# Two outputs of the last-but-one piece of an MLP moved behind the last group, and other PSUM banks for the last piece

### Which function is being tuned?

```python
e = jnp.stack([tbl_f[ids[:, f]] for f in range(40)], axis=1)   # 1024 x 40 x 16
for k in (k0, k1, k2):                                         # k: 128 x H x 40
    x = jnp.einsum('bhd,bmd,ohm->bod', x, x0, k)               # x starts as x0 = e
    outputs.append(jnp.sum(x, axis=-1))
z = jnp.concatenate(outputs, axis=1)                           # 1024 x 384
h = jnp.concatenate([z, dense_ctx], axis=1)
h = jnp.maximum(h @ W_top1 + b_top1, 0.0)                      # 1024 x 512
h = jnp.maximum(h @ W_top2 + b_top2, 0.0)                      # 1024 x 256
y = h @ W_top3
```

### Which lines change?

The sixth and seventh output of the fourth piece (numbers 26 and 27 of 0 to 34) leave the steps of the last group. The sixth now comes behind the four `dense_begin` and ahead of the last G, the seventh between the last G and z3, on PE as on ACT. Since bank pP is now in use there, the last piece's outputs take the banks pX1, Y1, Y3, Y0, Y2, Y4, pP in place of pX1, pP, Y1, Y3, Y0, Y2, Y4, and their waits for DVE's folds follow.

```diff
-DENSE_AT = [5 * n for n in range(DENSE_FIRST)] + [66 + 4 * n for n in range(BESIDE - DENSE_FIRST)]
+
+LATE = 2
+DENSE_AT = ([5 * n for n in range(DENSE_FIRST)]
+            + [66 + 4 * n for n in range(BESIDE - LATE - DENSE_FIRST)])
...
             w = PIECES[-1][1] - PIECES[-1][0]
-            return (pX1, pP, Y[1], Y[3], Y[0], Y[2], Y[4])[n - BESIDE][:, 0:w]
+            return (pX1, Y[1], Y[3], Y[0], Y[2], Y[4], pP)[n - BESIDE][:, 0:w]
...
             all_tiles(act, tile)
-            for t in range(TILE_CHUNKS - 2, TILE_CHUNKS):
-                copy_G((TILES - 1) * TILE_CHUNKS + t, TILES - 1, t)
+            copy_G(ALL_CHUNKS - 2, TILES - 1, TILE_CHUNKS - 2)
+            activate(BESIDE - 2)
+            copy_G(ALL_CHUNKS - 1, TILES - 1, TILE_CHUNKS - 1)
+            activate(BESIDE - 1)
             copy_z2(TILES - 1)
             copy_z3(TILES - 1, pG)
...
                 if k == 0:
                     pe.wait_ge(z1_ready, ALL_GROUPS)
-                if k == 1:
-                    pe.wait_ge(mlp_act, BESIDE)
-                if k > 1:
-                    pe.wait_ge(stt_done, STTS * (ALL_CHUNKS - 1) + BANK_M * (k - 1))
+                else:
+                    pe.wait_ge(stt_done, STTS * (ALL_CHUNKS - 1) + BANK_M * k)
...
             for n in range(4):
                 dense_begin(BESIDE + n)
+            dense_output(BESIDE - 2)
             make_G(K, TILES - 1, TILE_CHUNKS - 1)
+            dense_output(BESIDE - 1)
             for m in range(M):
                 z3_part(TILES - 1, m, pG)
```

### Where does the old version spend its time?

The page is one execution under the profiler, slowest core; times in us unless marked ns, Lnnn a source line. Parts: engine busy times, 40 slices in busy tenths (PEclk is TensorE's granted clock), DMA queues, the critical chain, the costliest instruction groups (busy, mean ns, idle before and its releaser), DMA issues.

```text
span 1392.7 us, 26056 instructions
## 1 busy us (share of the span) xinstructions
PE 1333.9 (96%) x5620; PEld 988.4 (71%) x5620; DVE 1062.2 (76%) x2978; ACT 811.8 (58%) x2805; POOL 1017.8 (73%) x870
## 2 busy tenths in 40 slices
PE   1889999999999999999999999999999999999998
PEld 1566777777677776777677776777777777777677
DVE  2578888888788888888787888887788887666563
ACT  1456666666566666666666666666666665555462
POOL 7788888787788778787787787878778786643341
PEclk9999999999999999999999999999999999999998
DMA  6531222222222222222222222222222222120000
GB/s 168 190 98 46 64 65 68 69 51 63 61 47 56 65 67 59 55 65 58 45 61 67 67 53 59 60 49 54 66 67 60 53 65 49 45 59 8 3 2 1
DMA packets 132158, 83.72 MB, mean 60 GB/s; under 512 B 93871, under 2 KB 99247, under 8 KB 131776
## 3 DMA queue, kind: packets, MB, share of 16 engines
q1 hardware_dynamic: 121792, 79.89, 21.2%
q0 software_dynamic: 10240, 2.64, 2.4%
HBM read 75.91 MB, written 3.94 MB: 57 GB/s over the span
## 4 chain that ended last, share of the span: by engine, by line
PE 87%; POOL 4%; DVE 3%; issue 3%; DMA 1%; ACT 1%; DVEq 0%; SPq 0%; POOLq 0%; ACTq 0%
PE Y L696 20%; PE Y L697 19%; PE Y L698 19%; PE pX L604 13%; PE pG L616 5%; PE pP L628 4%; POOL rows L311 3%; DVE acc L426 2%; DVE prod L390 1%; PE pP L674 1%; PE pG L628 1%; PE pG L592 1%; POOL acc L344 1%; PE pP L669 1%; PE pP L668 1%
## 5 line engine op out<-in xcount | busy, mean ns | idle before, releaser
L538 ACT ACTIVATE scaled<-Y,eT 128x128 f32<-128x128 f32 x2560 | 728.8, 370 | 522.1 <-PE Y L698 494.2
L426 DVE SCALAR_TENSOR_TENSOR acc<-Y,eT,acc 128x128 f32<-128x128 f32 x2560 | 715.2, 342 | 258.0 <-PE Y L698 238.2
L696 PE MATMUL Y<-k1H,xH 128*128 128x512 f32 x1280 | 637.5, 498 | 21.3 <-DVE acc L426 14.5
L344 POOL TENSOR_TENSOR acc<-acc,scaled 128x512 f32<-128x512 f32 x384 | 502.5, 1308 | 96.4 <-ACT scaled L538 81.0
L697 PE MATMUL Y<-k1L,xH 128*128 128x512 f32 x1280 | 507.3, 396 | 0.0
L698 PE MATMUL Y<-k1H,xL 128*128 128x512 f32 x1280 | 507.0, 396 | 0.0
L311 POOL DMA_INDIRECT rows<-in_table,idx x300 | 314.6, 1049 | 48.6 <-issue 18.9
L696 PEld LDWEIGHTS Y<-k1H,xH 128*128 128x128 f32 x1280 | 242.2, 189 | 127.0 <-issue 54.0
L340 POOL TENSOR_TENSOR acc<-scaled 128x512 f32<-128x512 f32 x128 | 166.7, 1302 | 192.4 <-ACT scaled L538 191.9
L697 PEld LDWEIGHTS Y<-k1L,xH 128*128 128x128 f32 x1280 | 243.4, 190 | 90.0 <-issue 52.8
L698 PEld LDWEIGHTS Y<-k1H,xL 128*128 128x128 f32 x1280 | 241.1, 188 | 57.3
(11 more groups left out here) (69 smaller groups left out, 294.7 us busy)
## 6 DMA issues: line engine op xcount, KB each, us to landing
prod<-e SPq DMA_DIRECT2D x224, 240.0 KB
eRep<-e SPq DMA_DIRECT2D x32, 240.0 KB
rows<-in_table,idx POOLq DMA_INDIRECT x300
eBlk<-eT SPq DMA_DIRECT2D x256, 10.0 KB
e<-rows SPq DMA_DIRECT2D x192, 20.0 KB
G<-in_k SPq DMA_DIRECT2D x1, 2560.0 KB, 11.2
mixed<-e SPq DMA_DIRECT2D x32, 80.0 KB
k<-in_k SPq DMA_DIRECT2D x1, 2560.0 KB
```

The lines of the kernel that those rows point to most:

```text
L344: pool.tensor_tensor(total, total, scaled[:, i, :], ALU.add).then_inc(add_done, 1)
L426: dve.scalar_tensor_tensor(total, Y[s % RING][:, q * H:(q + 1) * H], eT[:, g % 2, c, m:m + 1], total, ALU.mult, ALU.add).then_inc(stt_done, 1)
L538: o = act.activation(scaled[:, a, q * H:(q + 1) * H], Y[s % RING][:, q * H:(q + 1) * H], ACT.Copy, scale=eT[:, g % 2, c, m:m + 1])
L696: pe.matmul(y_, xH[:, half, x], k1H[:, w], start=True, stop=False)
```

### How fast was the old version?

| | before |
|---|---|
| median of 3 runs (lowest, highest) | 1392.04 us (1391.23, 1396.07) |
| profiled execution: time, span | 1394.51 us, 1392.7 us |
| busy: PE, DVE, GpSimd, ACT | 1333.9, 1062.2, 1017.8, 811.8 us |
| idle of ACT before its scaling of Y banks | 522.1 us, of it 494.2 us for PE |
| granted clock of TensorE, mean | 0.991 |

### What was predicted before the run?

The prediction took TensorE (PE) to bound the kernel in the last tile's last group. Its terms, -0.89 - 0.53 + 0.1 = -1.3 us with the clock at zero, took 1392.0 to 1390.6 us, range 1387.2 to 1392.6.

### Faster or slower?

Run time stayed within half a per cent, down by 0.19%.

| | before | after |
|---|---|---|
| median (lowest, highest), 22 runs each | 1391.6 us (1388.51, 1396.09) | 1389.35 us (1385.86, 1392.0) |
| ratio after/before, 95% interval | | 0.9981 (0.9972 to 0.999) |
| profiled execution: time, span | 1394.51, 1392.7 us | 1391.13, 1389.3 us |
| granted clock of TensorE, mean, of that execution | 0.991 | 0.993 |
| busy: PE, DVE, GpSimd, ACT | 1333.9, 1062.2, 1017.8, 811.8 us | 1331.7, 1063.2, 1020.9, 814.2 us |

The kernel became faster by 0.19%, some 2.6 us by the ratio (1.4 to 3.9), 2.25 us between the two medians, where 1.3 were forecast.

What follows compares the result with a forecast made beforehand.

Steps and rivals of the forecast that it cites:

- the clock: Last z3: 80 matmuls took 12.04 us, 8.9 at full pace; filling the gaps might save some 3 us; entered as zero.
- The two outputs cost 0.89 and 0.53 us of the chain.: Last group of the last tile: the sixth and seventh output take 0.89 and 0.53 us, pushing back every later Y bank.
- DVE waits for PE ahead of its last fold of the chunk before the last, and can start earlier by all of it; GpSimd and ScalarE (ACT) move along.: DVE's fold, after waiting 0.99 us for PE, can start 1.42 us earlier; GpSimd's last add should move along.
- The sixth output fills the gap with nothing to spare, 0.1 us; the seventh, in a gap of 0.53 us between the last G and the z3, is free.: Around the last G: sixth's 0.89 us fill PE's 0.87 us idle, charged 0.1; seventh costs nothing or a few hundredths.
- The other banks change no wait.: Last piece's reassigned banks: no added wait; the fourth first dense product needs DVE's third fold, which ends well before.
- The way to slower that was named: Full clock in the median before, the fall in the one after: 1392.0 - 1.3 + 3 = 1393.7 us.

### Why was the prediction right in its direction and its range, and short in its size?

The prediction said: two outputs of the MLP leave the PE-bound last group for places where PE was idle, which takes 1.3 us off the end of the path; the clock is left at zero; 1390.6 us, range 1387.2 to 1392.6. Measured: 1389.35 us against 1391.6, ratio 0.9981 (0.9972 to 0.999).

The main cause is in two parts. The first is the path. With the two outputs gone from it, the last group is shorter: from a G (two matmuls of TensorE, PE) early in that group to VectorE's (DVE's) last 20 folds it took 13.49 us in place of 15.09, 1.60 us less. All eight profiles, of these two kernels and of variants of them, agree: 15.08 or 15.09 us in the five with both outputs in the group, 13.49 us in the three without them.

The second is the clock. The moved sixth output fills a time of 0.87 us in which PE sat idle for DVE ahead of the last G, and that keeps TensorE at 2.4 GHz in the last z3, the 80 passes that follow. Each execution reports its mean granted clock, and a mean of 0.992 or less (most others lie about 0.994) marks one in which the clock was low for longer than usual. With that gap open 26 of 90 executions were so low. With it filled none of 57 was, whether the moved output filled it or extra matmuls whose results nobody reads, with both outputs left where they had been. In 12 of the 57 it was the only gap filled, in the others the 0.53 us between the last G and the z3 was filled too. The z3 took 12.0, 10.6, 10.4 and 9.2 us in the four profiles with the gap open, 9.2 us in all four with it filled.

What each part is worth on average is known less well. The 67 executions of the kernel before whose clock is known took 1392.29 us on average, the 34 of the kernel after 1389.45, 2.84 us less (give or take 0.7). With 1.60 for the path, some 1.2 us are left for the clock. Counted the other way, the 21 of the 67 at the low clock took 1394.44 us and the other 46 took 1391.30; 21/67 of these 3.14 us is 0.98 us for the average execution. That figure is rough, as the mean clock also counts falls elsewhere in the kernel: the 34 executions after, with the gap filled, still differ by 5 us between those at 0.993 and those at 0.996. The runs that did one part alone agree in direction only: with the two outputs left out and the gaps open the mean was 0.9 us under the kernel before beside it, for 1.6 of the path; with the gap filled and the outputs left in place it was 0.5 and 2.4 us under.

Point by point:

- "The two outputs cost 0.89 and 0.53 us of the chain." They freed 1.60 us, not 1.42. The 0.18 more can be seen in the chain of waits of the kernel before: the first matmul into a Y bank behind the seventh output took 0.43 us there, where others take 0.23 (and 0.43 us behind the seventh outputs of the three pieces ahead of it too). The forecast left this step out. Why it takes longer there is not shown.

```profile
1361.00 0.43 PE Y L696
1361.43 0.23 PE Y L697
```

- "DVE waits for PE ahead of its last fold of the chunk before the last, and can start earlier by all of it; GpSimd and ScalarE (ACT) move along." Right: DVE's wait of 0.99 us became 0.28, and GpSimd's last add, 13.50 us behind that early G before (1363.21 - 1349.71), came 11.92 us behind it after (1362.70 - 1350.78), 1.58 us sooner. It ended at 1364.00, 0.27 us ahead of the folds.
- "The sixth output fills the gap with nothing to spare, 0.1 us; the seventh, in a gap of 0.53 us between the last G and the z3, is free." The charge of 0.1 was not seen: from DVE's last sum (`x2`), which the last G waits for, to the z3 it took 1.41 us with both in, 1.40 us in a second profile of the kernel before (1368.65 to 1370.05). PE began the last G 0.08 us behind `x2` (1370.68 for 1370.60) in place of 0.05 (1371.14 for 1371.09), and did the seventh while ACT copied G (PE to 1372.00, ACT to 1371.95).
- "The other banks change no wait." So it was: the first halves of the last piece's four layer-1 outputs take 3.29 us in both kernels (1366.98 to 1370.27 before, 1366.47 to 1369.76 after), and from the copy of z3 to the end of ACT's last activation it took 6.3 us in both.
- The step that missed is the clock, which was put at zero because the timed executions "may already have been spared" the fall that the profile showed. Its price was read nearly rightly: some 3 us (3.1, from 8.9 us for the 80 matmuls at full clock), where 12.04 us against the measured 9.20 make 2.84. But large falls came in about a third of the executions and not in none, and the term measured about 1 us on average. The median of three runs was no evidence for zero: with one in three falling, it is most often one without. And the slowest of those three, 1396.07 us, lay 4.0 us over the median, further than the profiled execution with its 2.5. A third of 3 us was the better entry, though the share was counted only later; the sum would have been -1.3 - 1.0 = -2.3 us.
- The way to slower that was named was a fall in the kernel after and none before, 1393.7 us, which is above the range's end of 1392.6. None of the 34 executions of the kernel after shows a low mean clock, though a short fall would not show there.

So the direction came out for the reason that was given, and the path's share nearly in its size. The clock's share was left out of the sum, and only the range, which reached down to 1387.2 us, made room for it.

Of the clock, "TensorE: Matmul & The Clock Gate" in the Trainium skill, Part 1, says that its clock gate has a half and a full rate, and that how many matmuls run at half rate at a kernel's start differs from run to run of one kernel. This case's traces agree on the rates: before the last z3 and in it the level was 0.50 or 1.00 but for stretches that hold a change. They show such a spread at the kernel's end too: the same 80 matmuls took 12.0, 10.6, 10.4 or 9.2 us. The table at the end of the same page ("Why this matters for your kernels") tells the reader to avoid long idle gaps between bursts of matmuls. Here one of 0.87 us, behind 3.3 us of small matmuls, was enough in about a third of the executions, and the measurement decides.

### What carries over to other kernels?

When an engine waits on the path for another, small independent work that fits into that wait can be free, as here (1.41 us from `x2` to the z3 with it, 1.40 without), and takes its time out of the place where the engine is the bound; check from a common mark that the engines behind it move along. If the engine is TensorE and a long burst of matmuls follows the wait, look at the granted clock of that burst: filling the wait can be worth most of what moving the work is worth, on top of it (some 1.0 to 1.2 us beside 1.6 here). When a profile shows a fall of the clock and the timed runs scatter by as much as it costs, enter it with its share of the executions, not as all or nothing.

### What did the runs show that I had not expected?

- An idle time of 0.87 us was enough for a fall to 1.2 GHz, while with the 0.53 us behind it as the only open gap no execution of 12 was at the low mean clock.
- Falls of the same kind come in the middle of both kernels, behind some of the short pairs of idle times that PE has once per tile (0.96 and 0.86 us at 366 to 368 us in the kernel before), and not behind others of nearly the same length (1.02 and 0.85 us at 528 to 530 us). Nobody filled those.
- The fall's cost on one and the same 80 matmuls takes several sizes: 2.84, 1.3 and 0 us over the 9.2 at full clock, with the same gap of 0.87 us ahead of them.
- The kernel with both gaps filled and the one with only the first filled, without the move in either, took 1391.37 and 1390.17 us on average. Against the kernel before beside them, on two chips (1391.83 and 1392.58), that is 0.5 and 2.4 us less, though I had expected the same of both. The intervals of their ratios overlap (0.9985 to 1.0005 and 0.9973 to 0.9996): means of 11 or 12 runs of this kernel carry about 0.5 us of error each, and the time alone could not have settled the cause. The count of low-clock executions and the z3's duration did.
